# Token and image transpositions of a pipelined conv and attention kernel: from TensorE to VectorE's 32 x 32 squares and placed transfers

**Trace summary.** How to read it: one execution, slowest core, us unless ns; L and a number is a source line. 1 busy time by engine, 2 the same in 40 slices (tenths; PEclk the granted TensorE clock), 3 DMA queues, 4 the chain that set the end, 5 groups by cost and what they waited for, 6 DMA issues and landing times.

```text
span 4207.3 us, 108023 instructions
## 1 busy us (share of the span) xinstructions
PE 4001.1 (95%) x45828; PEld 1346.4 (32%) x45828; DVE 3239.3 (77%) x7811; ACT 3872.8 (92%) x4129; POOL 1789.1 (43%) x2042
## 2 busy tenths in 40 slices
PE   3899999999999999999999999999999999999985
PEld 1233333333333333333333333333333333333222
DVE  7468778778778777878777878778878877877756
ACT  0999999999999999999999999999999999999991
POOL 1125454345454335454335444335444334444324
PEclk7999999999999999999999999999999999999997
DMA  2101111111111101111111111111111111111100
GB/s 69 44 23 41 52 51 37 52 31 37 51 52 37 51 31 37 52 51 37 51 32 36 52 51 42 47 34 39 47 51 43 45 36 37 47 51 42 37 17 11
DMA packets 82339, 177.07 MB, mean 42 GB/s; under 512 B 6288, under 2 KB 7640, under 8 KB 81856
## 3 DMA queue, kind: packets, MB, share of 16 engines
q1 hardware_dynamic: 79568, 169.24, 12.4%
q10 hardware_dynamic: 2288, 0.92, 0.1%
HBM read 86.18 MB, written 83.89 MB: 40 GB/s over the span
## 4 chain that ended last, share of the span: by engine, by line
PE 73%; ACT 18%; DVE 4%; POOL 3%; issue 1%; DMA 0%; SPq 0%; DVEq 0%; POOLq 0%
PE sums_acc L488 35%; ACT probs L659 18%; PE bank L499 13%; PE scores L468 12%; PE bank L523 8%; PE bank L541 3%; POOL hidden L716 1%; PE bank L547 1%; POOL hidden L717 1%; DVE hidden L1147 1%; DVE context_t L1076 0%; DVE sums L1059 0%; DVE context L1068 0%; POOL hidden L718 0%; PE bank L581 0%
## 5 line engine op out<-in xcount | busy, mean ns | idle before, releaser
L659 ACT ACTIVATE probs<-scores 128x1024 f32<-128x1024 f32 x4096 | 3871.0, 1050 | 232.0 <-PE scores L468 214.4
L488 PE MATMUL sums_acc<-probs,values 128*32 128x512 f32 x16384 | 2137.2, 604 | 0.9 <-DVE sums L1059 0.6
L468 PE MATMUL scores<-queries,keys 32*128 32x512 f16 x8192 | 808.4, 385 | 83.4 <-ACT probs L659 82.3
L716 POOL TENSOR_TENSOR hidden<-hidden 128x512 f32<-128x512 f32 x253 | 346.3, 1369 | 851.8 <-DVE x L1134 694.6
L684 POOL TENSOR_TENSOR variance<-token_stats,eps 128x4 f32<-128x4 f32 x256 | 92.4, 361 | 1032.4 <-DVE token_stats L898 1032.4
L488 PEld LDWEIGHTS sums_acc<-probs,values 128*32 128x32 f32 x16384 | 346.4, 108 | 551.0 <-issue 525.1
L468 PEld LDWEIGHTS scores<-queries,keys 32*128 32x128 f16 x8192 | 205.7, 91 | 937.9 <-ACT probs L659 604.4
L1147 DVE TENSOR_TENSOR hidden<-bank,gates_unscaled 128x512 f32<-128x512 f32 x497 | 342.0, 688 | 180.6 <-PE bank L499 179.5
L523 PE MATMUL bank<-padded,w_conv 128*128 128x512 f16 x1674 | 414.8, 387 | 17.5 <-DVE padded L889 17.5
L499 PE MATMUL bank<-w_expert,normed 128*32 128x512 f16 x5988 | 416.6, 380 | 3.9 <-DVE x L1139 1.7
L499 PEld LDWEIGHTS bank<-w_expert,normed 128*32 128x32 f16 x5988 | 169.3, 96 | 365.2 <-DVE hidden L1147 152.5
(11 more groups left out here) (215 smaller groups left out, 3978.9 us busy)
## 6 DMA issues: line engine op xcount, KB each, us to landing
key_rows<-turned SPq DMA_DIRECT2D x128, 256.0 KB
query_rows<-turned SPq DMA_DIRECT2D x128, 256.0 KB
keys<-key_rows SPq DMA_DIRECT2D x128, 256.0 KB
queries<-query_rows SPq DMA_DIRECT2D x128, 256.0 KB
image<-in_x SPq DMA_DIRECT2D x32, 512.0 KB, 3.5
out_image<-image_out SPq DMA_DIRECT2D x32, 512.0 KB, 3.0
sums<-in_conv_w SPq DMA_DIRECT2D x1, 576.0 KB, 5.4
probs<-in_expert_w SPq DMA_DIRECT2D x1, 512.0 KB, 7.9
```

What stands on the lines that cost most here:

```text
L468: last = nc.tensor.matmul(scores[pair % 3][:, head % 2 * HALF:(head % 2 + 1) * HALF], keys[rows, quad, 128 * blk:128 * (blk + 1)], queries ...
L488: last = nc.tensor.matmul(sums_acc[STRIP * head:STRIP * (head + 1), :], values[:, blk, 8 * (quad // 2) + 2 * head + quad % 2, :], probs[:, ...
L659: nc.scalar.activation(probs[:, at % RING, :], scores[at % 3][:, :], ACT.Exp, scale=SCORE_SCALE).then_inc(probs_ready, 1)
L716: link(nc.gpsimd.tensor_tensor(pair[:, 0, :], pair[:, 0, :], pair[:, 1, :], ALU.add))
```

**Old kernel.**

| | before |
|---|---|
| time, median of 3 (lowest to highest) | 4207.96 us (4207.21 to 4208.48) |
| profiled execution: time, span | 4209.23 us, 4207.3 us |
| mean granted TensorE clock | 0.987 |
| TensorE busy | 4001.1 us, 95% |
| ScalarE busy | 3872.8 us, 92% |
| VectorE busy | 3239.3 us, 77% |
| GpSimd busy | 1789.1 us, 43% |
| chain that ended last, by engine | TensorE 73%, ScalarE 18%, VectorE 4%, GpSimd 3% |

**Computes.**

```python
x = x + _L0_conv_ref(_gn(x), L0_conv_weight, L0_conv_bias)      # 3x3, 128 -> 128 channels
t = _to_tokens(x)                                               # (B, 1024, 128)
t = t + _L1_attn_ref(_ln_t(t), ...)                             # 16 heads of 8, then feed-forward
t = t + _L1_ffn_ref(_ln_t(t), router_w, router_b, expert_w, expert_b)
x = _from_tokens(t, x)                                          # (B, 128, 32, 32)
```

**Modification.** The four transposition jobs of an image leave TensorE's list. `turn_layer0` and `turn_image` let VectorE transpose each 32 x 32 square in place of its block (into `scratch` and `image_out`), and SyncE places the squares with 16 transfers each: `move_tokens` into the token tile, `store_image` into the output, both in runs of 32 floats (128 bytes). The convolution's bias is now added to the image by VectorE (`bias_image`) in group 10. The last expert's second half moves from group 0 to 63 of its own step, the one before it to 62 and so on back to group 60, and `mix` of block 7 moves to the end of that step's list on GpSimd. The key jobs go from groups 41 and 42 to 40 and 42, and one `place_values` from 38 to 40. The steps without attention at the start keep the tokens' transposition on TensorE, and the last image keeps its own.

```diff
--- before.py
+++ after.py
@@ -72,24 +72,20 @@
 def schedule():
 
 
-    jobs = [(0, "tail", "expert", 7, 1)]
-    jobs += [(1 + n, "finish", "combine", 1, n) for n in range(2)]
+    jobs = [(1 + n, "finish", "combine", 1, n) for n in range(2)]
     jobs += [(4 + n, "conv", "conv", 0, n) for n in range(8)]
-    jobs += [(3, "tail", "image", 1, 0)]
     jobs += [(12, "finish", "features", 0, 0)]
     jobs += [(13 + 8 * i + j, "finish", "hidden", i, j) for i in range(2) for j in range(CHUNKS)]
     jobs += [(17 + 8 * i + n, "finish", "project", i, n) for i in range(2) for n in range(4)]
     jobs += [(29 + n, "conv", "conv", 1, n) for n in range(7)]
     jobs += [(36 + i, "finish", "turn_tokens", i, 0) for i in range(2)]
     jobs += [(38, "finish", "route", 0, 0)]
-    jobs += [(39 + i, "conv", "tokens", i, 0) for i in range(2)]
-    jobs += [(41 + i, "keys", "key", i, 0) for i in range(2)]
+    jobs += [(40 + 2 * i, "keys", "key", i, 0) for i in range(2)]
     jobs += [(45, "finish", "turn_gates", 0, 0)]
     jobs += [(46 + 3 * i, "finish", "expert_bias", i, 0) for i in range(2)]
     jobs += [(at, "finish", "expert", n // 2, n % 2)
-             for n, at in enumerate((43, 44, 47, 48, 50, 53, 54, 55, 56, 57, 58, 59, 61, 62, 63))]
+             for n, at in enumerate((43, 44, 47, 48, 50, 53, 54, 55, 56, 57, 58, 59, 60, 61, 62, 63))]
     jobs += [(51 + n, "attend", "combine", 0, n) for n in range(2)]
-    jobs += [(60, "finish", "image", 0, 0)]
     return sorted(jobs, key=lambda job: job[0])
 
 
@@ -99,6 +95,10 @@
 
 
 LAST_JOBS = sorted([(16,) + job[1:] if job[2:4] == ("hidden", 1) else job for job in JOBS], key=lambda job: job[0])
+LAST_JOBS = sorted(LAST_JOBS + [(60, "finish", "image", 0, 0)], key=lambda job: job[0])
+FINAL_JOBS = [(3, "tail", "image", 1, 0)]
+
+START_JOBS = sorted(JOBS + [(36 + i, "conv", "tokens", i, 0) for i in range(2)], key=lambda job: job[0])
 
 POOL_BLOCKS, DVE_BLOCKS = (0, 1, 3, 4, 6), (2, 5, 7)
 
@@ -122,7 +122,8 @@
 def numbered(stages):
 
     out, number = [], 0
-    for group, stage, kind, i, j in LAST_JOBS if "last" in stages else JOBS:
+    for group, stage, kind, i, j in LAST_JOBS if "last" in stages else FINAL_JOBS if stages == ("tail",) \
+            else JOBS if "attend" in stages else START_JOBS:
         if stage in stages:
             out.append((group, stage, kind, i, j, number))
             number += is_whole(kind, i, j)
@@ -168,6 +169,7 @@
 
         w_conv = sb("w_conv", [C, 2, 9, C], F16)
         bias_conv = sb("bias_conv", [128, C])
+        bias_channel = sb("bias_channel", [C, 1])
         ident = sb("ident", [128, 128])
         ident16 = sb("ident16", [128, 128], F16)
         ident_bf16 = sb("ident_bf16", [128, 128], BF16)
@@ -215,6 +217,8 @@
         normed = [sb(f"normed_of{n}", [128, BLOCKS, C]) for n in range(UNROLL)]
         scratch = sb("scratch", [128, 3, TOKENS])
         angle, turns, cosine = (scratch[:, n, :].rearrange("p (a c) -> p a c", a=BLOCKS) for n in range(3))
+
+        layer0_turned = scratch[:, 0, :].rearrange("p (b a c) -> p b a c", a=4, c=32)
         product = sb("product", [128, BLOCKS * HEADS, D])
         halves = sb("halves", [128, BLOCKS * HEADS, 2, D], F16)
         turned = sb("turned", [128, 2, TOKENS], F16)
@@ -278,6 +282,8 @@
         gates_t = sb("gates_t", [3 * STRIP, 2, 128], F16)
         mixed = x2
         image_out = sb("image_out", [C, TOKENS])
+
+        image_squared = image_out[:].rearrange("p (k b t) -> p k b t", b=4, t=32)
 
 
         block_stats = sb("block_stats", [128, 4, BLOCKS, 6])
@@ -325,7 +331,10 @@
         below_ready, weight_ready = sem("below_ready"), sem("weight_ready")
         gates_ready, gate_parts_ready = sem("gates_ready"), sem("gate_parts_ready")
         mixed_ready = sem("mixed_ready")
-        image_stored = sem("image_stored")
+        layer0_squares, image_squares = sem("layer0_squares"), sem("image_squares")
+        tokens_moved = [sem(f"tokens{n}_moved") for n in range(4)]
+        image_stored = [sem(f"image{n}_stored") for n in range(4)]
+        last_stored = sem("last_stored")
         vector_step = sem("vector_step")
         pool_step = sem("pool_step")
 
@@ -334,7 +343,7 @@
         expert_loads = [(raw_expert, expert_w)] + \
             [(raw_bias[STRIP * n:STRIP * (n + 1), :], expert_b[0:4 * EXPERTS, 0:4, :].rearrange("r a c -> r (a c)"))
              for n in range(3)]
-        loads = [(bias_conv, conv_b.rearrange("c one -> one c").broadcast_to([128, C])),
+        loads = [(bias_conv, conv_b.rearrange("c one -> one c").broadcast_to([128, C])), (bias_channel, conv_b),
                  (shift, theta), (ry_angle[:, 0, :], ry), (bias_combine, b_comb),
                  (w_hidden_rest[:, 0, :], w1), (bias_hidden, b1), (w_project, w2), (bias_project, b2), (gain1, g1),
                  (offset1, beta1), (gain2, g2), (offset2, beta2), (w_router_narrow, router_w),
@@ -409,21 +418,46 @@
                                      rows_of.rearrange("(n q s) t -> q n s t", q=2, s=STRIP)[q]) \
                             .then_inc(keys_moved[which], 16)
 
+            def store_image(at):
+
+
+                sp.wait_ge(image_squares, 2 * at + 2)
+                by_square = out[at, :, :].rearrange("(b c) (k a t) -> a c b k t", c=32, a=4, t=32)
+                for a in range(4):
+                    for b in range(4):
+                        sp.dma_start(by_square[a, :, b, :, :],
+                                     image_squared[32 * a:32 * (a + 1), :, b, :]).then_inc(image_stored[a], 16)
+
+            def move_tokens(at, kept):
+
+
+                sp.wait_ge(layer0_squares, 2 * (at - 2) + 2)
+
+                wait(sp, x2_ready, 2 * (at - UNROLL) + 2)
+                for a in range(4):
+                    for b in range(4):
+                        sp.dma_start(tokens[kept][32 * a:32 * (a + 1), :, 32 * b:32 * (b + 1)],
+                                     layer0_turned[32 * b:32 * (b + 1), :, a, :]).then_inc(tokens_moved[a], 16)
+
             def step_program(step, phase, stages):
                 jobs, base, where = job_counter(step, stages)
-                if "tail" in stages:
-                    sp.wait_ge(job_taken, base + where["image", 1, 0] + 1)
-                    sp.dma_start(out[step + OFFSET["tail"], :, :], image_out[:]).then_inc(image_stored, 16)
+                tail = step + OFFSET["tail"]
                 if "attend" in stages:
 
-                    if "tail" not in stages:
-                        wait(sp, scores_ready, step * PAIRS)
+                    wait(sp, scores_ready, step * PAIRS)
                     sp.wait_ge(spill_done[1], 16 * MOVES * step + 16 * MOVES)
                     move_keys(1)
+                if "tail" in stages and not is_last(tail):
+                    store_image(tail)
+                elif "tail" in stages:
+                    sp.wait_ge(job_taken, base + where["image", 1, 0] + 1)
+                    sp.dma_start(out[tail, :, :], image_out[:]).then_inc(last_stored, 16)
                 if "conv" in stages and ("pre" in stages or "attend" not in stages):
 
                     sp.wait_ge(job_taken, base + where["conv", 1, 6] + 1)
                     sp.dma_start(image[:], x[step + OFFSET["pre"], :, :]).then_inc(image_loaded, 16)
+                if "conv" in stages and "attend" in stages:
+                    move_tokens(step + OFFSET["conv"], (phase + OFFSET["conv"]) % UNROLL)
                 if "keys" in stages:
                     at = step + OFFSET["keys"]
 
@@ -436,7 +470,9 @@
                     spill_keys(1)
 
             steps(sp, step_program)
-            sp.wait_ge(image_stored, 16 * IMAGES)
+            for a in range(4):
+                sp.wait_ge(image_stored[a], 16 * MOVES * (IMAGES - 1))
+            sp.wait_ge(last_stored, 16)
 
         @block.tensor
         def _(pe):
@@ -529,11 +565,9 @@
                     elif kind == "tokens":
                         taken("conv", i, len(CONV_PARTS[i]) - 2)
                     else:
-                        behind = [blk for blk in range(4 * i + 4) if not is_last(at) or blk in POOL_BLOCKS]
-                        pe.wait_ge(mixed_ready, BLOCKS * at + len(behind))
-                        if is_last(at):
-
-                            pe.wait_ge(job_taken, base + number)
+
+                        pe.wait_ge(mixed_ready, BLOCKS * at + len([blk for blk in POOL_BLOCKS if blk < 4 * i + 4]))
+                        pe.wait_ge(job_taken, base + number)
                     source = {"turn_tokens": normed3, "image": mixed}
                     for n in range(4):
                         blk = 4 * i + n
@@ -740,8 +774,6 @@
                 done[0] = 0
                 finish, keyed, conv, pre = (step + OFFSET[stage] for stage in ("finish", "keys", "conv", "pre"))
                 finish_phase, keyed_phase = ((phase + OFFSET[stage]) % UNROLL for stage in ("finish", "keys"))
-                if "tail" in stages:
-                    mix(step + OFFSET["tail"], base, where, 7)
```

(41 more changed lines are left out.)

**Effect.** Run time went down by 0.61%.

| | before | after |
|---|---|---|
| time, median of 6 (lowest to highest) | 4208.0 us (4206.67 to 4209.35) | 4181.15 us (4180.63 to 4183.66) |
| ratio to before, 95% interval | | 0.9939 [0.9929, 0.9948] |
| span of the profiled execution | 4207.3 us | 4179.0 us |

The account below looks back on a forecast made before the run. TensorE (124.18 us) and ScalarE (121.10) were taken to share the limit of a 125.80 us image; 1.1 us less, minus 0.1, is 1.0 us an image, 31 us over 31 images: 4,177 us, range 4,145 to 4,212.

Parts of the forecast that it names:

- a gain of 1.0 us for each image: Whole step: 1.1 us less, minus 0.1 for tighter waits; 31 images give 31 us.
- An emptied group stops at ScalarE's 1.85 us; the rest is a lead that the groups behind use up.: Groups losing a transposition: 0.06 us saved directly, plus TensorE lead of at most 0.53 us each where TensorE-limited groups follow.
- 0.8 us behind groups 0 and 3.: Convolution behind groups 0 and 3: TensorE's gained lead saves 0.8 us an image.
- 0.3 us behind group 39, nothing in group 60.: Behind group 39 an image gains 0.3 us; group 60 takes an expert's product instead and saves nothing.
- 0.1 us for tighter waits on GpSimd's mixing.: Deduction from each image's gain: waits on GpSimd's mixing get tighter and cost 0.1 us.
- the milder way to a slower kernel: GpSimd falls behind in the unbroken run of experts; kernel near 4,220 us; all slower outcomes together 0.17.
- VectorE's extra pass costs nothing.: One more VectorE pass over the image, some 0.8 us, fits a stretch with room: busy 100.42 of 125.80 us.
- The squares land in time, 7.5 us of 15.7.: Moved tokens, 4,096 packets of 128 bytes, take 7.5 us over 16 engines, within about 15.7 between groups 38 and 46.
- The strongest counter-case: Packets at 105 ns take 27 us, group 46's moments start 10 us late, about 4,500 us; all slower outcomes 0.17.
- the 29 ns a packet behind the 7.5 us: Moved tokens' 128-byte packets: about 29 ns each, taken from the small queue's short packets by its share.

Follow-up runs that it names:

- the tokens' part alone: Kernel before plus bias_image, turn_layer0, move_tokens and key jobs in groups 40 and 42, the image staying on TensorE: 4200.52 us, ratio 0.9982.
- the image's alone: Changed kernel with the tokens' part undone: layer0 transposed by TensorE in groups 39 and 40, no bias pass or token transfers; 4192.02 us, ratio 0.9963.

**Why the prediction was right, and where it was right for half a reason.**

The prediction said 4177 us, in a range of 4145 to 4212, by a gain of 1.0 us for each image. Measured were 4181.15 us and 0.92 us. The number was near partly by luck: a wait that the sum left out made up for a lead that it took too large.

**The main cause.** TensorE and ScalarE share the pace of this kernel: a step (one image) of 125.84 us had 124 us of TensorE and 121 us of ScalarE. The change takes four transposition jobs of 0.59 us, 2.36 us, from TensorE, and a step gets 0.92 us shorter. 0.67 us of that is TensorE's shorter work. It was measured by putting transpositions of a constant back into the changed kernel, which nobody waits for: two jobs in groups 0 and 3 took 0.36 us a step and brought the kernel to 4193.55 us, two in groups 39 and 41 took 0.31 us and brought it to 4191.48 us. 0.24 us is a wait that disappeared: the transposition in group 3 needed what GpSimd added up from an expert's product made in group 0. With that wait alone removed (a constant transposed instead) the old kernel took 4202.24 us instead of 4208.2. The remainder is small: 0.09 us in groups 0 to 15, of which up to 0.06 us is by its length the expert's longer job leaving group 0 (not tested by itself), and 0.06 us given back in groups 48 to 63, where it arrives.

**"An emptied group stops at ScalarE's 1.85 us; the rest is a lead that the groups behind use up."** Right. Two jobs of 0.59 us, 1.18 us, returned 0.36 us in one place and 0.31 us in the other, 26 to 31%. Where the tokens' transpositions stood, the new chain is 21 exponentials in a row at 0.93 us, where it was TensorE's. And TensorE's idle time grew from 1.62 to 2.61 us a step.

**"0.8 us behind groups 0 and 3."** The sum was near (0.70 us), the reason only half: I put all of it down to TensorE's lead, which was worth 0.36 us. The step that failed is leaving out the wait for GpSimd, which was worth 0.24 us. It stood in the chain of waits of the old kernel as a run of GpSimd's pieces that ended in the transposition of group 3, and in TensorE's own rows as an idle time of 0.22 us in front of it:

```profile
1237.40 1.08 POOL hidden L717
1238.55 0.47 POOL hidden L718
1239.09 0.47 POOL x L719
1239.69 0.63 PE bank L541 x4
```

Lead and wait add up, with the 0.09 us above.

**"0.3 us behind group 39, nothing in group 60."** The first as measured, 0.30 us; at group 60 0.06 us were lost. Each part of the change alone gained at its own place: with the tokens' part alone the old kernel gained 7.3 us (4200.52), with the image's alone 15.8 (4192.02).

**"0.1 us for tighter waits on GpSimd's mixing."** Not found. What groups 48 to 63 lost is 0.06 us, the difference between an expert's product (0.65 us) and a transposition (0.59 us). Nor did GpSimd fall behind, the milder way to a slower kernel that was named: its share of the chain went from 3% to 0%.

**"VectorE's extra pass costs nothing."** Right: VectorE is busy 3238.6 us, before 3239.3. Its squares (0.70 us for 128 x 512) replace copies out of PSUM of 0.68 and 0.69 us, and the bias pass went into a stretch where it waited for the convolution.

**"The squares land in time, 7.5 us of 15.7."** In time, but by less than that, and the term was mis-sized: from the first transfer to the last landing it took 11.8 us, in a window of 13.5. Not the packets but their issue sets it, as SyncE's queue and VectorE in the changed kernel show:

```profile
1302.58 10.43 SPq L439 DMA_DIRECT2D tokens_of<-scratch  x16
1313.05 0.65 SPq L406 DMA_DIRECT2D key_rows<-turned  x1
```

```profile
1315.84 0.29 DVE L1183 COPY gates_t<-bank 96x256 f16<-96x256 f16 x1
1316.05 0.47 DVE L928 BATCH_NORM_STATS2 block_stats<-tokens_of 128x6 f32<-128x128 f32 x2
```

Sixteen transfers take 0.61 us each to issue, the last starts at 1312.4 us and lands 2.0 us later, and the moments that read the tokens begin at 1316.05 us, straight behind the operation before them. The margin is 1.6 us, not 8; in the whole execution VectorE waited for these transfers once, 0.2 us. The strongest counter-case, packets of 105 ns and some 4,500 us, was far off, and so were the 29 ns a packet behind the 7.5 us: between 1302.0 and 1314.4 us of the changed kernel, where the moved tokens are nearly alone, the main queue's 4357 packets took 27.2% of 16 engines, 12.4 ns each. (Over the whole execution the queue took 2552 us more for 261,008 packets more, 9.8 ns each, but that is net of the long packets of the 31 whole-image stores that went.)

**What to carry to other kernels.**

Where two engines share the pace, work taken from one may be worth only the lead that the following groups use up: here 26 to 31% of it. Look for the wait in front of the job as well as at its length; a quarter of this gain was such a wait. And don't take a stretch that the other engine sets for free room. Two transposition jobs of a constant, 1.18 us of TensorE, put into groups 13 and 15 of the changed kernel, took it to 4204.63 us. There ScalarE set the pace, but TensorE's rows show only 0.53 us of idle time in 10.17, and it was catching up behind the convolution. They cost 23.5 us, twice what they cost in groups 0 and 3 or 39 and 41.

**What the runs showed of the hardware.**

- Two small jobs in a stretch where ScalarE set the pace (groups 13 and 15) cost more, 0.73 us a step for 1.18 us of TensorE, than the same two in front of the TensorE-limited convolution (groups 0 and 3, 0.36 us).
- 32 KB in 256 runs of 128 bytes took SyncE's queue 0.61 us to issue and landed 2.0 us after, tile to tile as well as to memory; a 512 KB store in one transfer took 0.34 us to issue and 3.0 us to land. Sixteen small ones in a row were bound by their issue (10.4 us), not by the 12.4 ns a packet (4096 x 12.4 ns over 16 engines is 3.2 us).
- VectorE's transposition turned squares of 32 x 32 in this kernel, and transfers placed them. The Trainium skill states that it gives no more than such squares ("VectorE: DVE Perf Modes", section "The three transpose paths": "So you get a 4×4 grid of independently-transposed 32×32 blocks, not one 128×128 transpose."). The kernel agrees with it: its 16 transfers put the squares in place. With 0.70 us for 128 x 512 float32 and the transfers off the path, that was enough here for a full transposition.
